# Softmax sums as an extra column of the weighted sum, in a 32-sequence transformer block on one core

## What was changed

The ones move into `v_pad`. Each stationary window of 32 columns (`WINDOW`) now holds two heads' values and, at offsets 16 and 17, a column of ones for each of the two. A half writes its own 128 columns of the bank: 16 rows of values and two rows of sums per block of 32 rows. The second set of matmuls is gone. `normalize` becomes four dependent DVE operations: a transpose of 32x32 blocks of the bank (128x256) into `o_turn`, which puts the queries on the partitions and sums and values side by side; a reciprocal of 16 elements per partition; a product of 128 elements per partition from and to SBUF; a transpose of 32x32 blocks back into `feat`. PE's `weigh(b, 0)` waits for the first of these (`b_turn`) in place of the last. At the start DVE waits for POOL's zeros in the second buffer of `v_pad` before it writes the ones there.

```diff
+WINDOW = [0, 32, 80, 112]
+ONES_AT = [16, 49]
...
                 if r == 0:
-                    pe.wait_ge(b_norm, b) if b else pe.wait_ge(a_h0T, B)
+                    pe.wait_ge(b_turn, b) if b else pe.wait_ge(a_h0T, B)
...
                     for j in range(4):
                         rows = slice(VW * j, VW * (j + 1))
-                        mm(bank(AV_BANK)[rows, 0:P], v_pad[:, g % 2, s, j, VW * i:VW * (i + 1)], probs[:, (2 * b + r) % 3, f, j, :],
-                           i == 0, i == 3, True)
-                    for j in range(4):
-                        rows = slice(VW * j, VW * (j + 1))
-                        last = mm(bank(AV_BANK)[rows, P:2 * P], ones_pad[:, VW * i:VW * (i + 1)], probs[:, (2 * b + r) % 3, f, j, :],
-                                  False, i == 3, True)
+                        last = mm(bank(AV_BANK)[rows, r * P:(r + 1) * P], v_pad[:, g % 2, s, j, WINDOW[i]:WINDOW[i] + VW],
+                                  probs[:, (2 * b + r) % 3, f, j, :], i == 0, f == 1, True)
...
-            v.memset(v_pad[:, 0, :, :, :].rearrange("p s j c -> p (s j c)"), 0.0).then_inc(v_const_set, 1)
-            v.memset(ones_pad[:, :], 0.0).then_inc(ones_zero_set, 1)
-            dve.wait_ge(ones_zero_set, 1)
-            v.memset(ones_pad[:, :].rearrange("p (i c) -> p i c", i=4)[:, :, 0:DH], 1.0).then_inc(v_const_set, 1)
+            v.memset(v_pad[:, 0, :, :, :].rearrange("p s j c -> p (s j c)"), 0.0).then_inc(v_zero_set, 1)
+            dve.wait_ge(v_zero_set, 2)
+            for at in ONES_AT:
+                v.memset(v_pad[:, :, :, :, :].rearrange("p n s j (h c) -> p (n s j) h c", h=2)[:, :, :, at:at + 1], 1.0).then_inc(v_const_set, 1)
...
             def normalize(b):
                 dve.wait_ge(b_av, 2 * b + 2)
                 if b:
+                    dve.wait_ge(b_prod, b)
+                v.transpose(o_turn[:, :, :].rearrange("p (t s) c -> p t s c", s=2),
+                            bank(AV_BANK)[:, 0:2 * P].rearrange("p (s t c) -> p t s c", s=2, c=32)).then_inc(b_turn, 1)
+                dve.wait_ge(b_turn, b + 1)
+                v.reciprocal(rinv[:, :, :], o_turn[:, :, 16:18]).then_inc(b_rinv, 1)
+                dve.wait_ge(b_rinv, b + 1)
+                if b:
                     dve.wait_ge(b_norm, b)
-                v.reciprocal(rinv[:, :], bank(AV_BANK)[:, P:2 * P]).then_inc(b_rinv, 1)
-                dve.wait_ge(b_rinv, b + 1)
-                v.tensor_tensor(tile_cols(feat, b), bank(AV_BANK)[:, 0:P], rinv[:, :], ALU.mult).then_inc(b_norm, 1)
+                v.tensor_tensor(o_norm[:, :, :, :], o_turn[:, :, 0:16].rearrange("p g (e d) -> p g e d", e=2),
+                                rinv[:, :, :].unsqueeze(3).to_broadcast([P, NH // 2, 2, DH]), ALU.mult).then_inc(b_prod, 1)
+                dve.wait_ge(b_prod, b + 1)
+                v.transpose(tile_cols(feat, b), o_norm[:, :, :, :].rearrange("p g e d -> p (g e d)")).then_inc(b_norm, 1)
...
-            p.memset(v_pad[:, 1, :, :, :].rearrange("p s j c -> p (s j c)"), 0.0).then_inc(v_const_set, 1)
+            p.memset(v_pad[:, 1, :, :, :].rearrange("p s j c -> p (s j c)"), 0.0).then_inc(v_zero_set, 1)
```

More of the change, by code:

```diff
@@ L216, in build @@
         v_pad = sb("v_pad", [P, 2, GRP, NH // 4, VPITCH])
-        ones_pad = sb("ones_pad", [P, VPITCH])
         mx = sb("mx", [P, 2, 2, 2, 4])
@@ L222, in build @@
         probs = sb("probs", [P, 3, 2, 4, P])
-        rinv = sb("rinv", [P, P])
+        o_turn = sb("o_turn", [P, NH // 2, 32])
+        rinv = sb("rinv", [P, NH // 2, 2])
+        o_norm = sb("o_norm", [P, NH // 2, 2, DH])
         projT = sb("projT", [D, GRP, P])
@@ L240, in build @@
             sem(n + "_loaded") for n in ("first", "up_gate", "up_val", "down", "late", "cond"))
-        const_set, eye_b_set, v_const_set, ones_zero_set, stack_const_set, perm_set = (
-            sem(n) for n in ("const_set", "eye_b_set", "v_const_set", "ones_zero_set", "stack_const_set", "perm_set"))
+        const_set, eye_b_set, v_const_set, v_zero_set, stack_const_set, perm_set = (
+            sem(n) for n in ("const_set", "eye_b_set", "v_const_set", "v_zero_set", "stack_const_set", "perm_set"))
         cond_mm, scale0_set, t1_set, t2_mm, t2_set, c_set, mods_mm, mods_set, bias_mm, bias_set = (
@@ L257, in build @@
         m_stacked = sems("m_stacked", 2)
-        b_s, b_max, b_m, b_s2, b_exp, b_av, b_rinv, b_norm = (
-            sem("b_" + n) for n in ("s", "max", "m", "s2", "exp", "av", "rinv", "norm"))
+        b_s, b_max, b_m, b_s2, b_exp, b_av, b_turn, b_rinv, b_prod, b_norm = (
+            sem("b_" + n) for n in ("s", "max", "m", "s2", "exp", "av", "turn", "rinv", "prod", "norm"))
         c_proj_mm, c_proj, c_res_mm, c_x2, c_stats, c_mv, c_var, c_rstd, c_xc, c_xn, c_xT, c_h2T, c_f2_mm, c_yT, c_y_mm, c_out = (
@@ L670, in save_projection @@
                     if g == 0:
-                        act.wait_ge(v_const_set, 3)
+                        act.wait_ge(v_const_set, 2)
                     nc.scalar.copy(v_pad[:, g % 2, :, :, :].rearrange("p s j (i c) -> p (s j) i c", c=VPITCH // 4)[:, :, :, 0:DH],
```

## The computation

```
scores = jnp.einsum('bhqd,bhkd->bhqk', q, k) / math.sqrt(DH)
attn = jax.nn.softmax(scores, axis=-1)
o = jnp.einsum('bhqk,bhkd->bhqd', attn, v)
o = o.transpose(0, 2, 1, 3).reshape(B, P, H)
```

## The kernel as it stood

| | us |
|---|---|
| runs: median (lowest to highest) | 344.03 (340.81 to 345.67) |
| the profiled execution, its own time | 341.98 |
| its span, first to last instruction | 340.2 |

### Profiler output for the unedited kernel

The page is one execution under the profiler, slowest core; times in us unless marked ns, Lnnn a source line. Parts: engine busy times, 40 slices in busy tenths (PEclk is TensorE's granted clock), DMA queues, the critical chain, the costliest instruction groups (busy, mean ns, idle before and its releaser), DMA issues.

```text
span 340.2 us, 10136 instructions
## 1 busy us (share of the span) xinstructions
PE 301.8 (89%) x3916; PEld 181.7 (53%) x3916; DVE 265.8 (78%) x625; ACT 183.8 (54%) x291; POOL 171.7 (50%) x332
## 2 busy tenths in 40 slices
PE   3989998998987689999898989878877999999994
PEld 2444444554544357676767676767555454444441
DVE  5579999898899757888889888988876676666542
ACT  4346776786877356657665656556535333322330
POOL 8142686996976586373738382821143232333300
PEclk9999999999999779999999999999999999999998
DMA  7930000510410014152525243430000001111112
GB/s 262 297 65 3 1 1 7 137 54 15 133 46 3 5 43 120 50 137 69 139 66 137 70 118 90 118 89 6 9 4 6 1 0 31 31 33 31 32 33 62
DMA packets 26223, 21.69 MB, mean 64 GB/s; under 512 B 4384, under 2 KB 25536, under 8 KB 25920
## 3 DMA queue, kind: packets, MB, share of 16 engines
q1 hardware_dynamic: 25600, 20.11, 22.1%
q10 hardware_dynamic: 576, 0.94, 0.9%
HBM read 4.26 MB, written 2.10 MB: 19 GB/s over the span
## 4 chain that ended last, share of the span: by engine, by line
PE 69%; DVE 17%; issue 7%; POOL 3%; ACT 2%; ACTq 1%; DVEq 0%; POOLq 0%
PE psum L269 62%; DVE rinv L892 4%; DVE hid L831 3%; DVE mx L885 2%; PE psum L431 2%; PE psum L620 1%; PE psum L457 1%; DVE feat L894 1%; PE psum L532 1%; PE psum L465 1%; DVE x_tok L841 1%; POOL xn_tile L1062 1%; DVE stats L824 1%; DVE projT L899 1%; PE psum L577 1%
## 5 line engine op out<-in xcount | busy, mean ns | idle before, releaser
L885 DVE TENSOR_REDUCE mx<-psum 128x8 f32<-128x1024 f32 x64 | 77.7, 1217 | 18.6 <-PE psum L269 18.5
L716 ACT ACTIVATE probs<-psum 128x1024 f32<-128x1024 f32 x64 | 65.5, 1023 | 26.3 <-PE psum L269 26.3
L269 PE MATMUL psum<-w_early,h0T 128*128 128x512 f32 x128 | 70.5, 637 | 0.0
L269 PE MATMUL psum<-probs,v_pad 128*32 128x128 f32 x1024 | 53.8, 280 | 12.2 <-DVE feat L894 10.4
L269 PE MATMUL psum<-probs,ones_pad 128*32 128x128 f32 x1024 | 52.6, 275 | 0.0
L749 ACT ACTIVATE g_act<-psum,w_late 128x512 f32<-128x512 f32 x32 | 22.0, 688 | 46.5 <-PE psum L269 46.5
L269 PEld LDWEIGHTS psum<-probs,v_pad 128*32 128x32 f32 x1024 | 26.4, 110 | 28.8 <-issue 20.6
L892 DVE RECIPROCAL rinv<-psum 128x128 f32<-128x128 f32 x32 | 30.6, 956 | 6.4 <-PE psum L269 5.6
L269 PEld LDWEIGHTS psum<-probs,ones_pad 128*32 128x32 f32 x1024 | 31.7, 111 | 0.1
L1025 POOL CAST m_part<-mx 128x16 bf16<-128x16 f32 x32 | 6.3, 198 | 49.7 <-DVE mx L885 49.7
L269 PE MATMUL psum<-h2T,w_late 128*128 128x512 f32 x64 | 31.3, 605 | 0.0
(11 more groups left out here) (126 smaller groups left out, 551.9 us busy)
## 6 DMA issues: line engine op xcount, KB each, us to landing
q_st<-q_part SPq DMA_DIRECT2D x48, 128.0 KB
k_st<-k_part SPq DMA_DIRECT2D x48, 128.0 KB, 2.4
x_tok<-x SPq DMA_DIRECT2D x8, 256.0 KB, 8.8
out<-out_t SPq DMA_DIRECT2D x8, 256.0 KB, 2.2
w_late<-late SPq DMA_DIRECT2D x1, 1159.5 KB, 9.5
w_early<-early ACTq DMA_DIRECT2D x3, 256.0 KB, 5.8
k_st<-k_st SPq DMA_DIRECT2D x4, 128.0 KB, 5.0
q_st<-q_st SPq DMA_DIRECT2D x4, 128.0 KB
```

Source lines behind the costliest of these rows:

```text
L269: return nc.tensor.matmul(o, w, m, start=start, stop=stop, skip_group_check=shares)
L716: nc.scalar.activation(probs[:, n % 3, :, :, :].rearrange("p f j q -> p (f j q)"), psum[:, pair[0]:pair[1] + 1, :].rearrange("p a b -> p ( ...
L885: v.tensor_reduce(mx[:, c % 2, :, r, :], psum[:, pair[0]:pair[1] + 1, :].rearrange("p f (j k) -> p f j k", j=4), X_AXIS, ALU.max, negate=T ...
```

## Timing with the edit

Change in run time: -1.6%.

The kernel after the change takes 338.27 us as a median (336.07 to 341.48), the kernel before 344.43 beside it (340.71 to 345.77): a ratio of 0.984, 95% interval 0.980 to 0.988. The ratio leaves out the executions in a slower state and is not the quotient of the two medians. The profiled execution of after took 336.32 us, with a span of 333.7, for 341.98 and 340.2 before. The forecast was 335.7 in a range of 328 to 345.

The account below looks back on a forecast made before the run. PE was taken as the bound, with DVE just behind. Savings of 10.6 us, less 1.35 at the start and 1.0 for the clock, gave -8.3: 333.7 us profiled, 335.7 as a median, range 328 to 345.

Parts of the forecast that it names:

- cast_k batch: Batch with DVE's cast of k and no projection: DVE binds, 4.83 us with a 0.41 hold by POOL.
- projection batches: Batches with a q, k or v projection: PE's path allows no less than 3.80 us, taken for v and q.
- PE's path: PE's order from normalize's start n: maxima's transpose at 2.03, second maximum at n+2.65, so a projection batch takes at least 3.80.
- k batch: Batch with the k projection and DVE's cast of q: 3.68 + 0.34 = 4.02 us.
- Normalize: Four DVE operations: 1.29 us against 1.20 before, taken as 1.4 with 0.1 for POOL's splits of the maxima.
- The hold by POOL: DVE's product held by POOL's operation in the cast_k batch: 0.41 us, bounds 0 and 0.9.
- The wait `b_turn`: PE before `weigh(b, 0)`: met at n+0.44, costs nothing; without a projection to cover, 0.8 earlier than `b_norm`.
- The start: DVE waits for POOL's zeros, so the whole first stage starts 1.35 us later.
- The clock in the last stage: Last stage may begin at the lower clock because PE has little work before it: +1.0 us, between 0 and 2.
- transposes at half rate: Rival in normalize: transposes of 4-byte elements at half rate make normalize 1.78, cycle 17.73, about 346 us; chance 0.12.
- PE did get shorter: Answers the rival that PE's `weigh` doesn't get shorter and PE stays the bound: 348 us; chance 0.03.
- The lower clock in the cast_k batch: Rival: little PE work there drops the clock, next batch costs 1.4 us more, 344 or 352 us; chance 0.12.

Follow-up runs that it names:

- the own place: Kernel after the change with the transposed maxima in free columns of bank 0 instead of bank 7: 334.64 us, ratio 0.976.
- the kernel with the product from PSUM: Kernel after the change with the turned block in free columns of bank 0, `weigh(b, 0)` waiting for the product: 337.26 us, ratio 0.984.
- the cast on ACT: Kernel after the change with the casts of k of groups 2 to 7 done by ACT instead of DVE: 334.14 us, ratio 0.976.
- own place, both casts on ACT: Kernel after the change with transposed maxima in bank 0 and casts of k and q on ACT: 322.05 us, ratio 0.937; again 323.04, 0.943.

## Review

### Why the prediction held, and where it failed

The direction was right, the size within 2.6 us, and the bound of the cast_k batch, DVE. The bound of the projection batches was not: they wait for bank 7. That the sum came out as near as it did is in part luck. The table has 3.7 us less gain in the attention than predicted, and 2.0 more in the two stages around it, by an execution whose first stage ran faster and a last stage that didn't slow down. And the change of 1.6% falls in the 0.42 that the prediction gave to less than 2%, not in its 0.50 for a faster kernel.

- *PE's path*: the step that failed is "the transpose of the maxima starts 2.03". It was taken from PE's own order of work and left out that the transpose shares bank 7 with the projection: it starts at n+2.46, the second maximum at n+3.05, not 2.65. Projection batches take 4.12 to 4.19, not 3.80, and the k batch 4.19, not 4.02: 12.50 a cycle for 11.62. With the own place, 2.10, 2.71 and 3.85 came out. The code showed the shared bank, and the trace of before was enough to find that the bank came free at n+2.41; I looked only for waits that were visible.
- *The cast_k batch* was predicted too long, 4.83 for 4.52. The product was held by 0.10, not 0.41, as POOL's operation had only 0.24 left when it started. The prediction's own numbers had that: the product at n+0.76, 179.45, and POOL's operation over at 179.44; the 0.41 was taken over from the cast. The cast lasts 0.93, 0.12 more than at the median before. These two errors, +0.88 and -0.31 a cycle, make four times 0.57, the 2.3 us of the table.
- *`weigh`* 0.56: 0.58 measured. *Normalize*: first transpose 0.44 (0.438), reciprocal 0.26 (0.253), product 0.29 (0.29 at the median), second transpose 0.29 (0.312). The 0.1 for POOL's four small splits isn't there. The Trainium skill's figure for the second transpose ("VectorE: DVE Perf Modes", The three transpose paths: 311 ns for 128x128 in bf16) is what 128x128 in f32 takes here.
- *The hold by POOL*, as a mechanism, is shown: by the row of 0.39 ending 0.15 after POOL's operation, by 0.69 where the product starts earlier, and by its absence with one operand in PSUM. The Trainium skill ("SBUF — State Buffer", Who interferes with whom) has it that a VectorE instruction with two SBUF inputs and a GpSimd instruction that reads SBUF shut each other out; the trace agrees for VectorE's side, with 1.13 at the longest. In the steady attention it cost the changed kernel 0.10 a cast_k batch, because POOL's operation was hit late, and the 0.1 to 0.4 more that the prediction had worked out by that page didn't come. Of the three longest products, one of 0.77 lies on its chain of waits, at 246.85, and that batch took 4.43, for 3.98 in the kernel with the product from PSUM; the other two lie off it, where the chain goes through PE (256.44 to 261.34).
- *The wait `b_turn`* costs nothing in the steady attention and is worth 2 to 3 us against `b_norm`: where there is no projection to cover, as predicted, and in the end of the attention.
- *The start*, +1.35: the profiled pair shows -0.5 up to the first normalize, where the second up projections took 0.95 less in the execution of after. At a like clock the term is there, with 1.36 and 1.46 in two pairs of profiles; the medians give 2.4 on one chip, and the ratios 1.7 us across chips, with overlapping intervals.
- *The clock in the last stage*, +1.0: not there. It fell earlier, at 240 to 248, and was back at 258.
- *The rivals*: transposes at half rate are out (0.438 and 0.312). PE did get shorter. The lower clock in the cast_k batch didn't come in this kernel, though PE was busy only 2.92 of 4.52 there; it came with the own place, where the cast_k batch got longer, and twice with the cast on ACT, where it got shorter. So the rival was nearer than the 0.12 given to it would say.

### What to carry to other kernels

When work is taken from an engine, list for each later instruction on it every wait that it has in the code, those too that never showed as a wait, and work out when each would be met: the slack before (0.07 us here) tells how much of the gain is left. Two users of one buffer with different readers are one chain; a place of its own, with two casts moved to ACT, was worth three times the change itself (0.047 of the ratio, for 0.016). And when an engine is given idle time in one stretch, look at the granted clock of the next: a projection for nobody made the kernel with the own place faster.

### What the runs showed of the hardware that I had not expected

- Added work can shorten the time: with one dummy projection in cast_k batches the clock of 140 to 208 us went from 0.92 to 1.00, and the ratio from 0.976 to 0.955. Yet without it one cast_k batch of 4.81 us, with PE busy 2.98, kept the clock at 1.00, and the v batch after it took 3.88; the other four were followed by 4.58 to 4.72.
- The same kernel (own place, both casts on ACT) ran its first stage at a mean clock of 1.00 in one execution and of 0.96 in another, with the first normalize at 121.77 and 127.23 and times of 321.24 and 325.68. The window of 20 to 112 us in both:

```profile
20.00:112.00 92.00, 82.40 (x478) 43.20 (x476) 84.02 (x270) 64.04 (x121) 66.66 (x121) 1.00 0.14 37
20.00:112.00 92.00, 84.85 (x468) 44.81 (x466) 81.01 (x264) 62.35 (x119) 64.39 (x115) 0.96 0.14 38
```

  That is as much as the spread of 5 us in the runs of the kernel before, and it hides a shift of 1.3 us in any one pair of profiles.
- A product of 128 elements from SBUF, 0.29 us long, took up to 1.13 us beside POOL and ended 0.15 after POOL's operation; with one operand in PSUM none of 32 took over 0.292, beside the same operations.
- The block transposes of 4-byte elements cost little more than a plain operation: 128x256 from PSUM 0.44 us, 128x128 from SBUF 0.31, beside 0.29 for a product of 128x128.
